# One weight transfer behind the constants, and the rate products ahead of all weights

**Trace summary.** The page is one execution under the profiler, slowest core; times in us unless marked ns, Lnnn a source line. Parts: engine busy times, 40 slices in busy tenths (PEclk is TensorE's granted clock), DMA queues, the critical chain, the costliest instruction groups (busy, mean ns, idle before and its releaser), DMA issues. The chain is left out here.

```text
span 209.6 us, 3520 instructions
## 1 busy us (share of the span) xinstructions
PE 157.7 (75%) x1484; PEld 141.6 (68%) x1484; DVE 138.5 (66%) x198; ACT 20.4 (10%) x38; POOL 13.2 (6%) x29
## 2 busy tenths in 40 slices
PE   0795595799999394987949195864939587599973
PEld 0485594699999383876939185754938477499972
DVE  2611189999999591937649192765829285599994
ACT  2060287200000000000000000000000000000043
POOL 6000000000110101010010101010110500000000
PEclk9996589699999878596999979997996969789999
DMA  7999999999999999999999999999999898999991
GB/s 209 275 288 263 247 203 231 207 210 224 207 230 207 230 203 234 195 242 195 231 203 234 199 219 219 215 224 207 231 199 238 191 246 191 209 215 207 212 239 35
DMA packets 4070, 45.42 MB, mean 217 GB/s; under 512 B 608, under 2 KB 992, under 8 KB 1888
## 3 DMA queue, kind: packets, MB, share of 16 engines
q0 software_dynamic: 3344, 41.95, 94.2%
q1 hardware_dynamic: 720, 3.39, 4.3%
HBM read 86.76 MB, written 0.52 MB: 416 GB/s over the span
## 5 line engine op out<-in xcount | busy, mean ns | idle before, releaser
L402 DVE TENSOR_TENSOR seen<-seen,ring 128x2560 uint32<-128x2560 uint32 x30 | 84.7, 2822 | 43.6 <-DMA ring<-x_stream 43.1
L489 PE MATMUL acts<-w_parts,ring 128*128 128x193 bf16 x1008 | 94.6, 255 | 1.8 <-SPq L200 1.7
L489 PEld LDWEIGHTS acts<-w_parts,ring 128*128 128x128 bf16 x1008 | 90.8, 101 | 3.5 <-SPq L200 2.3
L489 PE MATMUL dirgen<-w_parts,ring 128*128 128x193 bf16 (+1 forms) x304 | 41.1, 292 | 36.9 <-DMA ring<-x_stream 20.2
L489 PEld LDWEIGHTS dirgen<-w_parts,ring 128*128 128x128 bf16 (+1 forms) x304 | 31.1, 113 | 45.9 <-DMA ring<-x_stream 21.2
L291 ACT ACTIVATE junk<-ring,minus_one 128x1536 bf16<-128x1536 uint16 (+1 forms) x2 | 2.3, 1148 | 163.1 <-DMA ring<-x_stream 163.1
L226 POOL DMA_DIRECT2D ring<-x_stream x14 | 7.6, 546 | 132.0 <-DVE seen L402 84.9
L519 PE MATMUL acts<-lin_block,w 128*128 128x128 f32 x26 | 5.2, 352 | 4.5 <-DMA w<-w_pairs 4.5
L364 DVE TENSOR_REDUCE sums_dg<-dirgen 128x128 f32<-128x384 f32 x16 | 8.6, 537 | 0.0
L351 DVE TENSOR_TENSOR w_rest<-acts,w_parts 128x512 f32<-128x512 f32 (+1 forms) x4 | 2.4, 592 | 9.1 <-ACT w_parts L278 8.8
L519 PEld LDWEIGHTS acts<-lin_block,w 128*128 128x128 f32 x26 | 4.7, 264 | 4.7 <-DMA w<-w_pairs 4.7
(11 more groups left out here) (58 smaller groups left out, 69.5 us busy)
## 6 DMA issues: line engine op xcount, KB each, us to landing
ring<-x_stream POOLq DMA_DIRECT2D x14, 2560.0 KB, 38.6
ring<-x_stream POOLq DMA_DIRECT2D x2, 1280.0 KB, 38.0
w<-w_pairs SPq DMA_DIRECT2D x1, 2048.0 KB, 21.3
ring<-x_stream POOLq DMA_DIRECT2D x2, 640.0 KB, 34.8
ring<-x_stream POOLq DMA_DIRECT2D x2, 384.0 KB, 35.7
w<-w_pairs SPq DMA_DIRECT2D x1, 576.0 KB, 3.7
out<-out_sb SPq DMA_DIRECT2D x1, 480.0 KB, 6.0
ring<-x_stream POOLq DMA_DIRECT2D x1, 256.0 KB, 37.6
```

What stands on the lines that cost most here:

```text
L402: nc.vector.tensor_tensor(seen[:, :], seen[:, :], ring[:, n % RING, :].bitcast(U32), ALU.bitwise_or).then_inc(checked, 1)
L489: return nc.tensor.matmul(region[:, t, 0:MOVING], entries, w_parts[rows, slot, 0:MOVING], start=start, stop=False, skip_group_check=True)
```

**Old kernel.**

- time, median of 3 runs (lowest to highest): 211.47 us (211.46 to 211.57)
- profiled execution: its own time, its span: 211.41 us, 209.6 us
- busy: TensorE, VectorE, ScalarE, GpSimd: 157.7, 138.5, 20.4, 13.2 us
- read from HBM, written: 86.76 MB, 0.52 MB
- moved by the 16 DMA engines, mean: 45.42 MB, 217 GB/s

**Computes.**

```python
def _multihot_emb(idx_int, W):
    x = idx_int.astype(jnp.float32)
    emb = jnp.einsum('bv,ev->be', x, W)
    return emb / jnp.sum(x, axis=1, keepdims=True)
rate_emb = emb_rate[rate_idx]
genre_emb = _multihot_emb(genre_idx, W_genre)
director_emb = _multihot_emb(director_idx, W_director)
actors_emb = _multihot_emb(actors_idx, W_actor)
feats = jnp.concatenate((rate_emb, genre_emb, director_emb, actors_emb), axis=1)
return jnp.einsum('bf,ef->be', feats, W_lin) + b_lin
```

**Modification.** The constants are issued ahead of the weights. The weights come in one transfer (128 rows of 21 KB) in place of two (128 rows of 4.5 KB and 128 of 16 KB). The 16 rate products, before between pair 8 and pair 9, stand ahead of pair 0, and pair 0 waits for the whole transfer. The waits for single onehot quarters become one wait for all four.

```diff
-            sp.dma_start(w_flat[:, 0:first_cols], w_pairs[:, 0:first_cols]).then_inc(w_landed[0], 16)
             sp.dma_start(small_raw[:, :], small).then_inc(small_landed, 16)
-            sp.dma_start(w_flat[:, first_cols:], w_pairs[:, first_cols:]).then_inc(w_landed[1], 16)
+            sp.dma_start(w_flat, w_pairs).then_inc(w_landed, 16)
...
             last.then_inc(hots_mm, 1)
+            pe.wait_ge(table_ready, 1)
+            pe.wait_ge(onehot_ready, HOT_BANKS)
+            for t in range(NB):
+                last = nc.tensor.matmul(rates_ps[:, t, :], onehot[:, t * P:(t + 1) * P], rate_table, start=True, stop=True)
+            last.then_inc(rate_mm, 1)
             pe.wait_ge(blocks_ready, 2)
-            pe.wait_ge(w_landed[0], 16)
+            pe.wait_ge(w_landed, 16)
             for i, (lo, hi) in enumerate(GROUPS):
                 if i >= BANKS:
                     pe.wait_ge(rest_done, i - BANKS + 1)
-                if i == 0:
-                    pe.wait_ge(table_ready, 1)
-                if i >= 2:
-                    pe.wait_ge(onehot_ready, min(i - 1, HOT_BANKS))
                 for pair in range(lo // 2, hi // 2):
-                    if pair == W_FIRST:
-                        pe.wait_ge(onehot_ready, HOT_BANKS)
-                        for t in range(NB):
-                            last = nc.tensor.matmul(rates_ps[:, t, :], onehot[:, t * P:(t + 1) * P], rate_table, start=True, stop=True)
-                        last.then_inc(rate_mm, 1)
-                        pe.wait_ge(w_landed[1], 16)
```

More of the change, by code:

```diff
@@ L145, in rec_head @@
         PART_AHEAD, DG_AHEAD, ACT_AHEAD = ROUNDS, 4, 2
-        w_landed = [sem(f"w_landed_{i}") for i in range(2)]
+        w_landed = sem("w_landed")
         tail_landed, small_landed = sem("tail_landed"), sem("small_landed")
@@ L173, in rec_head @@
         block = ctx.enter_context(nc.Block())
-        first_cols = W_FIRST * P
         @block.sync
```

**Forecast.** The DMA engines bound the kernel: 197.4 + 9.0 = 206.4 us of 209.6 us, with 3.2 us for start and tail. Same bytes, and the start's gain and loss cancel: 211.4 us, range 210.9 to 211.9.

**After the run.** New time over old: 1.0015, so close to no change.

Over 22 runs each, the kernel after took 211.76 us (211.50 to 212.50) and the kernel before 211.47 us (211.38 to 212.04): a ratio of 1.0015, 95% interval 1.0009 to 1.0021. The change costs about 0.3 us. That is small, but it is more than the runs leave in doubt, and it goes the other way than forecast. The profiled execution of the kernel after took 211.84 us, with a span of 210.1 us (before: 211.41 us and 209.6 us).

A forecast was written before the change was run, and what follows sets the result against it.

The forecast's parts named there:

- the DMA engines bound the kernel, with the same bytes: Whole kernel: stream's queue 197.4 us plus SyncE's 9.0 us make 206.4 of 209.6 us; the change moves the same bytes.
- the weights would land near 23.1 us: Weight preparation: one transfer of 21 KB rows, taking turns with the stream's rows, lands near the old last weights' 23.1 us.
- the later work on nine pairs: TensorE's preparation: nine pairs now wait for all weights, costing about 2.2 us, about 3 us with their banks' split; off the path.
- 12 us of slack: Block 4's request: asked for at 46.84 us, blocks ahead through at about 59 us, so 3 us later still finds a full queue.
- moving the rate products brings nothing: TensorE's preparation: the rate products were already done in a wait for weights, so moving them gains nothing.
- a small gain and a small loss cancel: Kernel start: 128 packets fewer save perhaps 0.1 to 0.2 us; weights behind the small transfer come up to 0.4 us later.
- The rival of the prediction: Kernel start: constants' short rows finish before weights' rows are ready, engines idle another half microsecond: 212.0 us; slower given 0.20.
- The share of 0.74: Third microsecond of the kernel before: the engines were taken to be busy for 0.74 of it.

**Why the prediction was wrong.**

The prediction said 211.4 us, with a range of 210.9 to 211.9 us. The measured 211.76 us lies in the range, but above the 211.47 us of the kernel before and not just below it, by a difference that the runs can tell from nothing. The step that decided this is the last of those below.

**That the DMA engines bound the kernel, with the same bytes: right.** The two queues took 206.5 us of the 16 engines after the change and 206.4 us before, while the end of the stream moved from 206.10 to 206.54 us.

**That the weights would land near 23.1 us: wrong, without effect.** They were there at 19.96 us. In the trace, 60 of the 128 rows of 21 KB started ahead of the stream's first row, which began at 5.9 us and no longer at 4.2 us, so only the rest had to take turns with it.

**That the later work on nine pairs is off the path, with 12 us of slack: right.** Block 4 was asked for 0.2 us later (47.04 against 46.84 us) and the DMA share showed no hole. How large the slack is was shown from the other side: with the single weight transfer in front of the constants, block 4 was asked for at 65.20 us, the engines stood still between 58 and 65 us, and the kernel took 220.92 us.

**That moving the rate products brings nothing: right.** Alone, it gave 211.52 us against 211.52 us.

**That at the start a small gain and a small loss cancel: the step that failed.** It set 0.1 to 0.2 us for 128 packets saved against up to 0.4 us for weights that are issued behind the constants, and took both as shares of a sum. In the sum they nearly do cancel: by the trace, the weights' rows took 0.17 us less per engine (6.84 against 7.01 us) and the constants' rows 0.23 us more (0.71 against 0.48 us). But the kernel waits for the last of 16 engines, and the main cause of the measured loss is that the engines are further apart after the change. When the first block of the stream lands, they are 1.32 us apart (21.51 to 22.83 us); before, they were 0.64 us apart, but for one engine that had been held by a fetch of instructions, a packet of 16 KB that takes 0.89 to 0.98 us of the engine that carries it. At block 4, the first engine is where it was (69.93 against 69.95 us), the mean one is 0.23 us later and the last 0.62 us later, and the last landing of the stream is 0.44 us later. That one late engine is enough was shown by holding one: 64 KB more on a single engine, 0.16 us in the mean, made the kernel before 1.0 us slower.

The last engine at block 4 is one that a fetch of instructions held, before the change and after it, and in both it loses about 1.1 us by that. What differs is how late it was until then: its part of block 0 ended at 21.59 us before and at 22.09 us after. So the spread of the engines and the fetches make the late engine together. Five of the 22 runs of the kernel after took over 212 us and only one of the 22 before; that the fetches meet a later engine in those is possible, but not shown.

The rival of the prediction, engines that idle for half a microsecond behind the constants' short rows, named the right place and not the mechanism. In the first 6 us, the records of the packets sum to 4.08 us per engine before and 3.96 us after, so idling grew by about 0.1 us. The share of 0.74 that the prediction took for idling in the third microsecond was one of booking: the engines were busy for 0.94 of it.

What parts the engines, the constants in front or the single transfer of long rows, is not settled. With the constants in front and the two weight transfers as they were, the kernel took 212.80 us against 211.52 us. But there the whole set of engines is late, by 1.0 us in the mean at the first block, most of it because the same rows took 0.86 us longer per engine; after the whole change that sum is only 0.06 us. With the single weight transfer in front of the constants, the mean engine is no later than before (21.78 against 21.88 us), and yet the engines are 1.67 us apart. So the order alone costs time, and the single transfer alone parts the engines. What each does within the whole change is open, because the late constants spoil the time of every run that has the single transfer without the constants in front of it on the same queue.

On top of the constants in front, the merge, for which the prediction saw 0.1 to 0.2 us, seems to give most of the loss back, as the difference of two runs tells: 212.80 us with two weight transfers, 211.76 us with one and with the rate products moved, which alone do nothing. The order and the merge without the moved rate products were not run.

Each kernel's first rows take long. Before, 26 of the 128 rows of 4.5 KB took over 1.2 times their median of 0.178 us, up to 0.88 us, and the constants' rows behind them all took 0.06 us. After, 23 of the constants' 128 rows are long (up to 0.46 us), and so are 16 of the weights' rows behind them, up to 1.91 us against a median of 0.79 us; the engines take up their first rows of weights anywhere from 2.40 to about 3.5 us. Why a first row takes long stays open. So does whether weights ready at once behind the constants would bring the 0.3 us back: the run meant to tell, with the weights on ScalarE's queue, was 8 us slower for another reason, the constants at 20.3 us.

**What to carry to other kernels.**

Where 16 DMA engines bound a kernel from start to end, work out the end from the latest engine and not from the mean. Here an unevenness of the start was not made up: the last engine was 0.62 us later at block 4, and the stream still ended 0.44 us later. The increments of an early block show it, and what holds a single engine afterwards, as a fetch of instructions does, comes on top. Before short transfers are put behind long ones, or on a busy queue, count their rows per engine, not their bytes. And take a change that does little apart: one part of this one, the order of issue, costs about a microsecond by itself, and the whole only 0.3 us.

**What the runs showed of the hardware.**

Short rows wait for long ones, mostly one by one. The constants are 172.5 KB in 128 rows of 1.4 KB, eight to an engine. In front they were used at 3.24 us; behind the single weight transfer, their first row began at 16.71 us and the last landed at 27.79 us. In between, an engine mostly took one row of the constants after each row of the stream: on one engine they began at 16.71, 18.29 and 19.87 us. That is 1.58 us apart, about a row of the stream (1.53 us) and one of theirs (0.07 us here). Around the end of the stream's first block, from 21 to 23 us, several went through at once. On another queue beside the weights they were used at 20.29 us.

Fetches of instructions hold a DMA engine. Four packets of 16 KB took 0.89 to 0.98 us each in the kernels before and after, over half the time of a row of the stream, and the engine that carries one comes out about 1.1 us later. The Trainium skill, Runtime: NRT & Kernel Launch, section "Instruction fetch mechanics", says that instructions are refilled in 16 KiB blocks through a DMA queue of the sequencer's own, at a cost that is mostly hidden. The trace agrees in the size, and with the first fetch moved by 3.9 us the time stayed at 211.52 us. But hidden from the engine that fetches is not hidden from the DMA engines here: in the kernels before and after, the last engine at block 4 is one that a fetch had held.
